# Graph layers on one core: a third probability buffer and a new SyncE order behind the last adjacency rows, W2 products from float16 halves, a new order of the last tiles

## The diff under test

It has three parts. SyncE's order behind the last adjacency rows: the transpose of x1 tile 29 goes behind that of probability step 246, and the one of step 247 comes right after it; a place in gT becomes a third probability buffer from step 240 on, and four are used from step 248 on; x1 tile 30 is transposed on TensorE, as tile 31 was already, instead of by DMA. W2 products: W2 is scaled and split once into float16 halves, z is split into halves by ScalarE (high) and VectorE (low), and a product is three float16 matmuls; the scale 1/(row scale) goes into VectorE's addition of the residual. Last tiles: their W2 products stand at other places between the pieces of the last chunk, VectorE's work on them has a written order, and the very last tile is normalised by VectorE.

```diff
+Z_DOWN = 2.0 ** -13
+Z_LO_AT = 2
+W2_MAX_AT, W2_SCALE_AT, W2_HI_AT, W2_LO_AT = NB + 8, NB + 11, NB + 12, NB + 14
-END_AT = {(0, 3): 24, (0, 5): 25, (0, 7): 26, (1, 2): 27, (1, 6): 28, (2, 2): 29, (2, 6): 30}
+END_AT = {(0, 2): 24, (0, 4): 25, (0, 5): 26, (0, 7): 27, (1, 3): 28, (1, 6): 29, (2, 3): 30}
+X1_EARLY = 7
+TAIL_BUFFERS = (2, 0, 1) * 2 + (2, 0) + (3, 1, 2, 0) * 2
...
+def p_buffers():
+    buffers, before, last = [], [], {}
+    for e in range(NS):
+        b = e % 2 if e < TAIL - KB else TAIL_BUFFERS[e - (TAIL - KB)]
+        buffers.append(b)
+        before.append(last.get(b))
+        last[b] = e
+    return buffers, before
...
-        psp_tail = [gT[:, i, :] for i in range(2)] + psp
+        p_places = psp + [gT[:, i, :] for i in range(2)]
+        p_buffer, p_before = p_buffers()
         def p_split(e):
-            return psp[e % 2] if e < TAIL else psp_tail[e % 4]
+            return p_places[p_buffer[e]]
...
@@ SyncE
                 if 0 <= e < NS:
                     transpose_p(e)
+                if s == NS:
+                    transpose_x1(NT - 3)
+                    transpose_p(TAIL - 1)
...
-                    if kb == XT_AT + 1:
+                    if kb == XT_AT + 1 and r < NT - 1:
                         transpose_x1(r - 2)
...
-            transpose_p(TAIL - 1)
-            store_at(TAIL - 1)
             for i in range(KB):
                 transpose_p(TAIL + i)
+                if i == 1:
+                    store_at(TAIL - 1)
                 if i == 3:
                     store_x1(NT - 2)
-                if i == 4:
-                    transpose_x1(NT - 2)
+                if i == 6:
+                    sp.wait_ge(p_x1, 1)
+                    sp.wait_ge(d_x1, 16 * (NT - 1))
+                    sp.dma_start(xr[:, :], x[P * (NT - 1):P * NT, :]).then_inc(d_xr, 16)
@@ TensorE
-            def last_x1_transposes():
-                pe.wait_ge(v_x1, NT)
+            def last_x1_transposes(r):
+                pe.wait_ge(g_id, 4)
+                pe.wait_ge(v_x1, r + 1)
                 for k in range(KD):
                     last = pe.transpose(x1t_bank[:, P * k:P * (k + 1)], xr[:, P * k:P * (k + 1)], ident)
...
+                if s == NS + X1_EARLY:
+                    last_x1_transposes(NT - 2)
                 if s - NS in ADJ_AT:
                     adj_transposes(ADJ_AT.index(s - NS))
...
@@ TensorE, o_rows
                 elif i == 0:
                     pe.wait_ge(a_z, k + 1)
+                    pe.wait_ge(v_z, k + 1)
...
-                pe.matmul(o_bank[n % 3][:, :], z_f[k % Z_RING][:, P * i:P * (i + 1)], w2_s, start=True, stop=True).then_inc(p_o, 1)
+                zh, zl = (z_hl[k % Z_RING][:, CW * part + P * i:CW * part + P * (i + 1)] for part in range(2))
+                product(o_bank[n % 3][:, :], [(zh, zl, w2_hl[:, 0:D], w2_hl[:, D:2 * D])]).then_inc(p_o, 1)
@@ ScalarE, exponentials
-                before = e - (2 if e < TAIL else 4)
-                if before < 0:
+                before = p_before[e]
+                if e < 2:
                     act.wait_ge(d_gout[0], 16 * TW * NT // XG // 2)
-                elif e < TAIL or e >= TAIL + 2:
+                elif before is None:
+                    act.wait_ge(p_qk, TAIL if p_buffer[e] == 2 else NS)
+                else:
                     act.wait_ge(d_pt[before % PT], 16 * (before // PT + 1))
...
-                if i == 5:
-                    x1_hi(NT - 2)
+                if i == 7:
+                    last_x1_hi(NT - 2)
@@ ScalarE, z_out
-                for i in range(TW):
-                    last = act.activation(z_f[n % Z_RING][:, P * i:P * (i + 1)], acc_bank[n % 2][:, P * i:P * (i + 1)],
-                                          ACT.Copy, scale=inv_z[:, TW * c + i:TW * c + i + 1])
-                last.then_inc(a_z, 1)
+                act.activation(z_hl[n % Z_RING][:, 0:CW], acc_bank[n % 2][:, :], ACT.Copy, scale=Z_DOWN).then_inc(a_z, 1)
...
-            finish(31)
+            act.wait_ge(v_o, 1)
+            act.dma_start(out[output_rows(NT - 1), :], o_row[(NT - 1) % O_RING]).then_inc(d_out[(NT - 1) % O_RING], 16)
@@ VectorE
-                dve.tensor_tensor(o, o_bank[n % 3][:, :], x1_res[n % O_RING], ALU.add).then_inc(v_or, 1)
+                dve.scalar_tensor_tensor(o, o_bank[n % 3][:, :], inv_o[:, output_tile(n):output_tile(n) + 1], x1_res[n % O_RING],
+                                         ALU.mult, ALU.add).then_inc(v_or, 1)
...
+            def z_lo(n):
+                dve.wait_ge(a_z, n + 1)
+                minus_hi(z_hl[n % Z_RING][:, CW:2 * CW], acc_bank[n % 2][:, :], Z_DOWN, z_hl[n % Z_RING][:, 0:CW]).then_inc(v_z, 1)
...
+                if n > NC and b == Z_LO_AT:
+                    z_lo(n - NC - 1)
...
+            z_lo(NC - 2)
+            o_stats(24)
+            o_stats(25)
+            o_stats(26)
+            z_end_lo(0)
+            o_stats(27)
+            o_stats(28)
+            o_stats(29)
+            z_end_lo(1)
+            o_stats(30)
+            z_end_lo(2)
+            o_stats(31)
+            i = (NT - 1) % O_RING
+            dve.wait_ge(g_orstd, NT)
+            dve.tensor_scalar(o_row[i], o_row[i], mv[:, i, 0:1], rstd[:, i:i + 1], ALU.subtract, ALU.mult).then_inc(v_o, 1)
@@ GpSimd
-            for n in range(NT):
+            for n in range(NT - 1):
...
+            i = (NT - 1) % O_RING
+            pool.wait_ge(v_ovar, NT)
+            pool.wait_ge(a_o, NT - O_RING)
+            pool.tensor_tensor(rstd[:, i:i + 1], veps[:, i:i + 1], col["minus_half"], ALU.pow).then_inc(g_orstd, 1)
```

More of the change, by code:

```diff
@@ L119, in output_plan, with output_tile @@
     return at
+def output_tile(n):
+    return TW * ORDER[1][n // TW] + n % TW
 def output_rows(n):
-    t = TW * ORDER[1][n // TW] + n % TW
+    t = output_tile(n)
     return slice(P * t, P * (t + 1))
@@ L164, in gnn_program @@
         a_row = sb("a_row", [P, NT], F32)
+        inv_o = sb("inv_o", [P, NT], F32)
         a_all = sb("a_all", [P, NT], F32)
@@ L178, in gnn_program @@
                  "k_l00", "k_l01", "k_l10", "k_l11", "e_v", "k_u",
-                 "e_h", "s_h", "b1_s", "ab1", "minus_half", "minus_one"]
+                 "e_h", "s_h", "st_w2", "mx_w2", "e_w2", "s_w2", "b1_s", "ab1", "minus_half", "minus_one"]
         sc = sb("sc", [P, len(names)], F32)
@@ L233, in gnn_program @@
         hs = [ring[:, i, :] for i in range(2)]
-        z_f = [ring[:, 4 + i, :] for i in range(Z_RING)]
+        z_hl = [ring[:, 4 + i, :].bitcast(F16) for i in range(Z_RING)]
+        w2_hl = ring[:, 8, :].bitcast(F16)
         w2_s, b2_row = ring[:, 6, :], ring[:, 7, :]
@@ L277, in gnn_program @@
             sem("p_" + s) for s in "wv pre v g qk pv y adj x1 unit h o end".split())
+        a_w2, v_w2, v_z, v_o = sem("a_w2"), sem("v_w2"), sem("v_z"), sem("v_o")
         a_bias, a_xs, a_wv, a_m, a_w1, a_xt, a_v, a_gf, a_g, a_sum_s, a_exp, a_p, a_ah, a_x1, a_y, a_hs, a_h, a_z, a_o = (
@@ L596, in y_rows @@
             def y_rows(r):
-                if r < NT - 1:
+                if r < NT - 2:
                     pe.wait_ge(d_x1t, 16 * (r + 1))
                 else:
-                    pe.wait_ge(a_x1, NT)
-                    pe.wait_ge(v_xl, NT)
+                    pe.wait_ge(a_x1, r + 1)
+                    pe.wait_ge(v_xl, r + 1)
                 if r == 0:
@@ L657, in o_rows @@
                 if n == 0:
-                    pe.wait_ge(d_late, 32)
+                    pe.wait_ge(a_w2, 1)
+                    pe.wait_ge(v_w2, 3)
                 if n >= NT - TW:
                     pe.wait_ge(a_z, k + 1 + PIECE_OF[i])
+                    pe.wait_ge(v_z, k + 1 + PIECE_OF[i])
                 elif i == 0:
                     pe.wait_ge(a_z, k + 1)
+                    pe.wait_ge(v_z, k + 1)
                 if n >= 3:
                     pe.wait_ge(v_or, n - 2)
-                pe.matmul(o_bank[n % 3][:, :], z_f[k % Z_RING][:, P * i:P * (i + 1)], w2_s, start=True, stop=True).then_inc(p_o, 1)
+                zh, zl = (z_hl[k % Z_RING][:, CW * part + P * i:CW * part + P * (i + 1)] for part in range(2))
+                product(o_bank[n % 3][:, :], [(zh, zl, w2_hl[:, 0:D], w2_hl[:, D:2 * D])]).then_inc(p_o, 1)
             outputs = output_plan(0)
@@ L673, in _ @@
                 if n == 0 and b == X1_LAST:
-                    last_x1_transposes()
+                    last_x1_transposes(NT - 1)
                 if n == 0 and b == Y_LAST[0]:
@@ L692, in _ @@
                     pe.wait_ge(a_z, n - NC - 1)
+                    pe.wait_ge(v_z, n - NC - 1)
                 dst = acc_bank[n % 2][:, :].rearrange("p (i c) -> p i c", i=TW)
@@ L709, in _ @@
             pe.wait_ge(a_z, NC - 2)
+            pe.wait_ge(v_z, NC - 2)
             for piece, (first, count) in enumerate(PIECES):
@@ L864, in x1_hi, with last_x1_hi @@
                 act.activation(x1s[:, 0:D], xr[:, :], ACT.Copy, scale=X1_UP).then_inc(a_x1, 1)
-            def last_x1_hi():
-                act.wait_ge(p_x1, 1)
```

(59 more changed lines are left out.)

## What the kernel has to compute

```python
def _L0_gnn_ref(x, adj, adj, Wq, bq, Wk, bk, Wv, bv):      # attention with the adjacency as a bias
    q = x @ Wq.T + bq; k = x @ Wk.T + bk; v = x @ Wv.T + bv
    a = q @ k.T * scale + spatial_encoding + edge_encoding # both encodings are adj
    return softmax(a, axis=-1) @ v

def _L1_gnn_ref(x, adj, W1, b1, W2, b2):
    h = relu(adj @ (x @ W1) + b1)
    return adj @ (h @ W2) + b2

x = layernorm(x + _L0_gnn_ref(...))     # x: 4096 x 512, adj: 4096 x 4096, float32
x = layernorm(x + _L1_gnn_ref(...))     # W1: 512 x 128, W2: 128 x 512
```

## Where the time went without the edit

| what | value |
|---|---|
| time, median of 3 runs | 1926.7 us |
| the profiled execution: its time, its span | 1926.87 us, 1924.8 us |
| TensorE (PE) busy | 1902.6 us, 99% of the span |
| VectorE (DVE) busy | 1064.0 us, 55% |
| ScalarE (ACT) busy | 861.3 us, 45% |
| GpSimd (POOL) busy | 114.5 us, 6% |
| TensorE busy in 1500 to 1520, 1520 to 1540, 1540 to 1560 us | 18.06, 18.62, 18.85 us of 20 each |
| TensorE busy in 1560 to 1900 us | all of it |
| TensorE busy in 1900 to 1925 us | 18.08 of 25 us |

### One profiled run, no edit

The page is one execution under the profiler, slowest core; times in us unless marked ns, Lnnn a source line. Parts: engine busy times, 40 slices in busy tenths (PEclk is TensorE's granted clock), DMA queues, the critical chain, the costliest instruction groups (busy, mean ns, idle before and its releaser), DMA issues.

```text
span 1924.8 us, 26332 instructions
## 1 busy us (share of the span) xinstructions
PE 1902.6 (99%) x9216; PEld 888.1 (46%) x9216; DVE 1064.0 (55%) x2031; ACT 861.3 (45%) x1859; POOL 114.5 (6%) x208
## 2 busy tenths in 40 slices
PE   7999999999999999999999999999999999999998
PEld 3444444444444444444444444444444444444445
DVE  7875666666666666666666666666666620001223
ACT  5654454555555545555554555555455510101112
POOL 0000000000000000000000000000000000002334
PEclk9999999999999999999999999999999999999999
DMA  8563599999999999999999999999999999979995
GB/s 273 119 144 85 132 234 224 233 227 222 231 224 223 228 231 221 234 224 225 226 225 230 225 228 227 225 226 227 229 222 227 222 357 387 387 289 389 394 394 204
DMA packets 800580, 465.54 MB, mean 242 GB/s; under 512 B 645696, under 2 KB 653376, under 8 KB 800192
## 3 DMA queue, kind: packets, MB, share of 16 engines
q1 hardware_dynamic: 790944, 447.08, 93.7%
q10 hardware_dynamic: 9504, 16.79, 2.4%
HBM read 223.09 MB, written 92.01 MB: 164 GB/s over the span
## 4 chain that ended last, share of the span: by engine, by line
PE 95%; DMA 2%; DVE 1%; ACT 1%; SPq 1%; issue 0%; POOL 0%; POOLq 0%; DVEq 0%; ACTq 0%
PE bank L496 14%; PE bank L497 14%; PE bank L498 14%; PE bank L591 11%; PE bank L593 11%; PE bank L592 11%; PE bank L700 5%; PE bank L702 5%; PE bank L701 5%; PE bank L665 1%; PE bank L503 1%; DMA tsp<-tsp 1%; DMA xv<-in_x 0%; DMA adj_in<-in_L_gnn_Wk 0%; PE bank L722 0%
## 5 line engine op out<-in xcount | busy, mean ns | idle before, releaser
L838 ACT ACTIVATE tsp<-ring,sc 128x512 f16<-128x512 f32 x252 | 181.9, 722 | 620.5 <-DMA tsp<-tsp 620.1
L1209 DVE SCALAR_TENSOR_TENSOR ring<-bank,sc,adj_in 128x512 f32<-128x512 f32 x256 | 192.1, 750 | 383.2 <-PE bank L498 377.7
L591 PE MATMUL bank<-xv,tsp 128*128 128x512 f16 x1024 | 388.1, 379 | 4.6 <-DMA tsp<-tsp 3.0
L496 PE MATMUL bank<-xT,gT 128*128 128x512 f16 x1024 | 388.1, 379 | 0.0
L497 PE MATMUL bank<-xT,gT 128*128 128x512 f16 x1024 | 388.1, 379 | 0.0
L498 PE MATMUL bank<-xT,gT 128*128 128x512 f16 x1024 | 388.1, 379 | 0.0
L592 PE MATMUL bank<-xv,tsp 128*128 128x512 f16 x1024 | 388.1, 379 | 0.0
L593 PE MATMUL bank<-xv,tsp 128*128 128x512 f16 x1024 | 388.1, 379 | 0.0
L1040 DVE SCALAR_TENSOR_TENSOR tsp<-adj_in,s_a,tsp 128x512 f16<-128x512 f32 x248 | 184.7, 745 | 61.8 <-ACT tsp L846 61.5
L1040 DVE SCALAR_TENSOR_TENSOR tsp<-ring,sc,tsp 128x512 f16<-128x512 f32 x252 | 187.7, 745 | 5.0 <-ACT tsp L838 5.0
L830 ACT ACTIVATE ring<-ring,bias 128x512 f32<-128x512 f32 x256 | 180.9, 707 | 7.4 <-DVE bias L1226 7.4
(11 more groups left out here) (212 smaller groups left out, 2116.0 us busy)
## 6 DMA issues: line engine op xcount, KB each, us to landing
xv<-at_dram SPq DMA_DIRECT2D x66, 1024.0 KB, 11.3
adj_in<-in_adj SPq DMA_DIRECT2D x256, 256.0 KB, 3.4
at_dram<-tsp SPq DMA_DIRECT2D x248, 256.0 KB, 3.2
xT<-at_dram SPq DMA_DIRECT2D x21, 1024.0 KB, 15.4
adj_in<-at_dram SPq DMA_DIRECT2D x18, 1024.0 KB, 10.9
xv<-in_x SPq DMA_DIRECT2D x8, 1024.0 KB, 11.8
g_dram<-tsp SPq DMA_DIRECT2D x32, 256.0 KB, 3.8
gT<-g_dram SPq DMA_DIRECT2D x32, 256.0 KB, 3.7
```

The costliest lines, as they stand in the source:

```text
L496: pe.matmul(dst, ah, bh, start=(i == 0), stop=False)
L591: pe.matmul(dst, ah, vh, start=(kb == 0 and j == 0), stop=False)
L838: act.activation(p_split(e)[:, 0:BANK], p, ACT.Copy, scale=col[f"p_up{batch(TW * kb)}"]).then_inc(a_p, 1)
L1209: dve.scalar_tensor_tensor(t, s_bank[s % S_BANKS][:, :], col[f"k_l{batch(s // KB)}{batch(TW * (s % KB))}"], adj_in[:, s % AR, :], ALU.mult ...
```

## Timing with the edit

The edit saved 0.50% of the run time.

The changed kernel takes 1917.05 us (median of four, 1916.84 to 1917.40) where the kernel before takes 1926.69 us: 0.9950 of it, 95% interval 0.9933 to 0.9967, or 9.6 us less. The forecast was 1916.4 us with a range of 1913 to 1920.5 us.

The account below looks back on a forecast made before the run. The prediction took TensorE, busy in 99% of the span, to bound the kernel. Its terms, 6.8 + 3.3 - 0.4 + 0.6 = 10.3 us less, gave 1916.4 us, with a range of 1913 to 1920.5 us.

Parts of the forecast that it names:

- SyncE's order: Last probability rows: step 246's transpose goes out some 2.3 us earlier; about 3.3 of TensorE's 4.5 us of waits come back.
- W2 products: Convolutions: three float16 products take about 0.65 us against 0.86 us for one float32; 6.8 us less over 32.
- Low halves of z: Convolution chunks: VectorE gets z's low half, with several half units before the first output tile; no cost on TensorE.
- new transposes on TensorE: Last probability rows: moving tile 30's x1 transposes to TensorE adds 0.4 us.
- The step that missed: Last probability rows: DMA latency stays, so about 3.3 us of the 4.5 us of waits come back.
- a second miss: Last probability rows: with a third buffer ScalarE no longer waits for landings; no size of its own given.
- The end: Last tile: about 0.4 us for its low half, but shorter final product and VectorE pass replacing ScalarE's; net 0.6 us less.
- The sum: Whole kernel: 6.8 + 3.3 - 0.4 + 0.6 = 10.3 us less, giving 1916.4 us.

## Looking back

### Why the forecast came out right, and where its sum was off

**The main cause is the W2 products.** They run on TensorE, which has no idle time in the convolutions: it was busy for all of 1560 to 1900 us before and after. A float32 product of 128x512 held it for 0.86 us, three float16 ones hold it for 0.65 us, and the convolutions, with 31 of the 32 products, went from 356.5 to 350.05 us: 6.5 us of a gain of 9.6 us (1926.69 to 1917.05 us). With float32 products put back and all else left as changed, the kernel took 1923.55 us instead of 1917.05 us and its convolutions 356.5 us again. With a fourth float16 matmul in each product it took 1924.20 us and its convolutions 356.5 us too. Every time of these two kernels, 1922.39 us at the least, lies above every time of the changed one, 1920.17 us at the most. So the float32 product cost four streams of 512 columns, and the change saves one. The forecast put 6.8 us on this for all 32 products (32 times its 0.21 us is 6.7 us), and the step held. By the Trainium skill, "FP8 and Floating Point Precision", section "TensorE Precision Notes", a true FP32 product takes four passes through the array; the trace agrees, with 0.86 us for one float32 product and 0.86 us for four float16 ones. By the Trainium skill, "TensorE: Matmul & The Clock Gate", section "Back-to-back issue gap", the isolated gap at the higher clock is N / 2.4 + 2.5 ns, 216 ns for 512 columns, and the sustained spacing in a stream of weight load and matmul pairs is about 131 ns. The trace agrees with the first figure and not with the second: in such a stream the starts stand 0.21 to 0.22 us apart at a granted clock of 1.00, and the measurement decides.

**Low halves of z cost nothing in the chunks.** The forecast held that VectorE's new pass, which takes the low half of z, has time enough before the first output tile. TensorE showed no wait for z before the last piece of the last chunk, though VectorE's busy time between 1560 and 1900 us rose from 51.1 to 65.7 us.

**SyncE's order: the mechanism was right, the size too large.** The forecast said that the transpose of step 246 would go out some 2.3 us earlier with the x1 transpose behind it, and that 3.3 us of 4.5 us of TensorE's waits would come back, less 0.4 us for new transposes on TensorE: 2.9 us net. The transpose went out at 1513.32 instead of 1517.10 us, of which 1.48 us is a head start that the whole execution had, so 2.3 us. The waits fell from 4.5 to 1.8 us, 2.7 us, and the stretch to the end of the attention shortened by 2.4 us. The step that missed is that a transpose would land as long after its issue as before: the transposes land later. The one of step 246 went out 2.3 us earlier, but took 4.5 us until TensorE had it (1513.32 to 1517.84) instead of 3.8 us (1517.10 to 1520.89), so its wait fell by 1.6 us, from 2.83 to 1.27 us. These are medians from issue to landing between 1500 and 1550 us, of the transposes that read from the buffers in gT, the first line before, the second after:

```profile
tsp<-gT SPq DMA_TRANSPOSE x4, 4.1
```

```profile
tsp<-gT SPq DMA_TRANSPOSE x5, 5.6
```

They are not of the same steps; for the transposes from the other buffers, adjacency among them, the median went from 3.3 to 3.7 us. TensorE's two other waits that are left, 0.24 and 0.26 us, end with such landings. The chain of waits after:

```profile
1517.34 3.40 DMA tsp<-tsp
1520.77 0.73 ACT tsp L879
...
1524.92 5.62 DMA tsp<-gT
1530.59 0.39 PE bank L621
...
1536.04 6.61 DMA tsp<-gT
1542.69 0.39 PE bank L621
```

The chain shows a second miss. By the forecast, ScalarE no longer waits for landings with a third buffer. It waits less, not no longer: 10.9 instead of 23.8 us on the landings of probability transposes from 1460 to 1512 us, and 4.2 instead of 7.5 us from 1512 to 1545 us. The landing at 1520.74 us holds its next high half until 1520.77 us, and the transposes behind it in turn.

Why the transposes land later is open. The stretch from 1500 to 1550 us moved 248 instead of 228 GB/s, and some 1 MB loads of the next stage go out earlier in it, but the first of them goes out at 1524.14 us, so it cannot have slowed the transpose of step 246, and no run took the loads away. With SyncE's part alone undone the kernel took 1920.05 us, 3.0 us more by the medians, and its waits were 5.7 us. But its five times (1917.72 to 1922.85 us) overlap with those of the changed kernel, so this part's share, about 2.4 us in the two profiled executions, is known only roughly.

**The end: this step failed in the first trace of the changed kernel, not in the second.** The forecast took the stretch behind the last matmul of the last chunk to be 0.6 us shorter, by adding up its links: a low half more, a shorter product, VectorE's pass instead of ScalarE's and a GpSimd step. It took 9.06 us instead of 8.07 us. The shorter last product was in the forecast twice, here and among the 32 (0.2 us). And the sum of links left out the queue in front of the first one. ScalarE finishes tile 29 ahead of scaling the last piece of z, and both views below are of the changed kernel, ScalarE's timeline:

```profile
1901.88 0.44 ACTq L977 DMA_DIRECT2D tsp<-x_dram  x1
...
1906.99 0.81 ACT L974 ACTIVATE tsp<-tsp,shift,rstd 128x512 f32<-128x512 f32 x1 [3.40 <-POOL shift L1506]
1907.84 0.34 ACTq L981 DMA_DIRECT2D out<-tsp  x1
1908.23 0.28 ACT L997 ACTIVATE ring<-bank 128x128 f16<-128x128 f32 x1 [0.42 <-ACT tsp L974]
```

and GpSimd's:

```profile
1904.78 1.27 POOL L1491 TENSOR_TENSOR tsp<-tsp,ring 128x512 f32<-128x512 f32 x1 [2.03 <-DMA tsp<-x_dram]
1906.00 0.19 POOL L1503 TENSOR_TENSOR minus_mean<-mv,sc 128x1 f32<-128x1 f32 x1
1906.14 0.55 POOL L1504 TENSOR_TENSOR rstd<-veps,sc 128x1 f32<-128x1 f32 x1
1906.77 0.19 POOL L1506 TENSOR_TENSOR shift<-minus_mean,rstd 128x1 f32<-128x1 f32 x1
```

The last residual was asked for at 1901.88, could be used by GpSimd from 1904.78 and took it until 1906.05; only then came the statistics of tile 29, then ScalarE's pass at 1906.99, then z at 1908.23, though TensorE had started its last matmul of the chunk at 1906.34. But this chain is not always the last to end. In another profiled execution of the same kernel that residual was asked for at 1900.55 us, TensorE waited 0.7 us instead of 2.4 us, and the stretch took 7.49 us, 0.6 us less than before, as forecast. With z scaled ahead of tile 29 it took 7.42 and 7.44 us, and the kernel 1917.25 and 1917.24 us, which the spread of the times does not tell from the changed kernel's 1917.05 and, in another series, 1918.81 us. So the loss of the order is up to 1.6 us in an execution and not shown in the mean.

**What the forecast could not have: the start.** 1.48 us of the 9.4 us between the two spans were there before the parts that changed, 1.28 us of them at 114 us. Over eight profiled executions the last adjacency row's sum came between 1510.78 and 1512.29 us, and the stretch from 114 us to that sum repeated within 0.4 us, so most of this scatter is in the first 114 us. The two latest, 1512.26 and 1512.29 us, are those of the two kernels with SyncE's old order. At 114 us, long before that part of the program, they were the two latest already (114.64 and 114.57 us); whether that is chance is open.

**The sum came out close in part by luck.** The forecast's 10.3 us was 0.7 us above the 9.6 us between the medians and 0.9 us above the 9.4 us between the spans. In the traces compared, it put 0.5 us too much on SyncE's part (2.9 us against 2.4 us) and 0.1 us on 31 products (6.6 us against 6.5 us), and the end missed by 1.8 us (0.8 us gained with the last product, against 1.0 us lost). A start 1.5 us shorter, which no step of the forecast had, took back most of it. In the other profiled execution of the changed kernel the three stretches gave 2.3, 6.2 and 0.6 us, 9.1 us in all, and the start another 1.3 us. The kernel's median in that series was 1918.81 us, 7.8 us under the 1926.65 us before, so the gain itself is known to some 2 us.

### What to carry to other kernels

Where TensorE has no idle time, count how often it streams the columns: a float32 product held it as long as four float16 ones, and three products of float16 halves save a quarter, if other engines have room for the split. Ahead of work that the last result waits for, look through the whole queue of each engine on the way, since one late load can hold it up through two other engines. To judge a change of some microseconds, cut the traces into stretches at common events: here the totals scattered by some 5 us within a kernel, while the stretch with the products repeated within 0.6 us and showed 6.1 to 6.7 us in every pair of a kernel with the short products and one with the long.

### What the runs showed of the hardware that was not expected

DMA transposes of one size landed after 3.40 us (issued at 1517.34 us), 5.62 us (1524.92) and 6.61 us (1536.04) in the chain of waits of the changed kernel, with the DMA engines busy all along (share 1.05 from 1500 to 1550 us), so a schedule that leaves 4 us for a landing fails in places.

The first 114 us, with the same work in all kernels, ended between 113.36 and 114.64 us (GpSimd's fifth reduction across partitions). In the two traces compared, the first eight float32 matmuls took 6.38 us and 5.33 us; over all eight traces they took 5.25 to 6.53 us, and 5.25 and 5.33 us are those of the changed kernel's two, which have the two earliest starts. The kernel that differs from it only in the order of two of ScalarE's last steps took 6.47 and 6.24 us in its two. Why is open.
